# A transformer step written as one sequence, and a slot attention in which TensorE and the value rows carry the bias additions

### What does this kernel compute?

```python
# slot attention, per batch: slots (512 x 128), context k, v (154 x 128)
for _ in range(3):
    prev = slots
    q = _ln(slots, lnq_g, lnq_b) @ wq + bq
    logits = jnp.einsum('bnd,bkd->bnk', k, q) / scale
    attn = jax.nn.softmax(logits, axis=-1) + EPS_ATTN
    attn = attn / jnp.sum(attn, axis=1, keepdims=True)
    upd = jnp.einsum('bnk,bnd->bkd', attn, v)
    slots = upd @ wu + bu + prev
    h = _ln(slots, lnm_g, lnm_b) @ w1 + b1
    slots = jax.nn.gelu(h, approximate=False) @ w2 + b2 + slots
    slots = _ln(slots + x_cls[:, None, :], lnp_g, lnp_b)
```

```python
# transformer, 6 layers
xn = _adaln(x, noise_emb, n1_w[i], n1_b[i])
q, k, v = jnp.split(xn @ qkv_w[i].T, 3, axis=-1)      # q and k then take _rope
x = x + _attn(q, k, v, src_mask).reshape(B, L, D) @ so_w[i].T
xn = _adaln(x, noise_emb, n2_w[i], n2_b[i])
x = x + (attention of _rope(xn @ cq_w.T) over the 154 context rows) @ co_w[i].T
xn = _adaln(x, noise_emb, n3_w[i], n3_b[i])
h = jax.nn.gelu(xn @ f1_w[i].T + f1_b[i], approximate=False)
x = x + (h @ f2_w[i].T + f2_b[i])
```

### Which lines change?

In the slot attention the tile `prev` is gone. `bu` is added once to the rows `vwu` of the values times `wu`: the shares of one slot are divided by their sum (column 128 of `vwu`, which is 1), so the bias comes out whole. The class vector with `b2` enters the last product as one more matmul with one row of ones, in the same accumulation. VectorE adds to `slots` in place. In the transformer the plan, before made of 49 slots filled from tables and spread by a rule, is now one written sequence. The pieces are the same.

```diff
@@ -87,7 +87,7 @@
         cls_b2 = sb("cls_b2", [P, BATCH, D])
         c_sb = sb("c_sb", [P, BATCH, 2, D])
         slots = sb("slots", [P, TILES, D])
-        prev = sb("prev", [P, TILES, D])
+        ones = sb("ones", [1, P])
         c_xh = sb("c_xh", [P, 2 * BATCH, D])
         c_mv = sb("c_mv", [P, 2 * BATCH, 2])
         c_rstd = sb("c_rstd", [P, 2 * BATCH])
@@ -129,8 +129,8 @@
             "ctx_aggr", "x_aggr", "c_rstd_done", "x_rstd_done", "ctx_done")
         x_normal, sigma_ready, bias_ready, neg_ready, exp_done = mem.sems(
             "x_normal", "sigma_ready", "bias_ready", "neg_ready", "exp_done")
-        share_ready, attn_ready, mass_ready, prev_ready, gain_done = mem.sems(
-            "share_ready", "attn_ready", "mass_ready", "prev_ready", "gain_done")
+        share_ready, attn_ready, mass_ready, bias_folded, gain_done = mem.sems(
+            "share_ready", "attn_ready", "mass_ready", "bias_folded", "gain_done")
         out_ready, out_free, round_done, x_added, cls_ready = mem.sems(
             "out_ready", "out_free", "round_done", "x_added", "cls_ready")
 
@@ -196,6 +196,7 @@
         def _(pool):
             nc.gpsimd.memset(c_sb[:, :, 1, :], 0.0).then_inc(zeroed, 1)
             nc.gpsimd.memset(minus_half[:, :], -0.5).then_inc(ready, 1)
+            nc.gpsimd.memset(ones[:, :], 1.0).then_inc(cls_ready, 1)
             for b in NB:
                 nc.gpsimd.memset(vwu[b][:, 1, :], 0.0).then_inc(ready, 1)
             pool.wait_ge(ready, 1 + BATCH)
@@ -219,26 +220,22 @@
             pool.wait_ge(loaded_rows, 32)
             nc.gpsimd.tensor_tensor(cls_b2[:, :, :], cls_b2[:, :, :], over_tiles("b2", BATCH), ALU.add)\
                 .then_inc(cls_ready, 1)
-            pool.wait_ge(cls_ready, 1)
+            pool.wait_ge(cls_ready, 2)
+            bu = rows[:, ROWS_1["bu"], :]
+            for b in NB:
+                pool.wait_ge(l_free, setup_n(VALUES_U, b) + 1)
+                nc.gpsimd.tensor_tensor(vwu[b][:, 0, 0:D], vwu[b][:, 0, 0:D], bu, ALU.add)
+                nc.gpsimd.tensor_tensor(vwu[b][0:CTX - P, 1, 0:D], vwu[b][0:CTX - P, 1, 0:D], bu[0:CTX - P, :], ALU.add)\
+                    .then_inc(bias_folded, 1)
             with pool.Fori(0, ROUNDS) as r:
                 for b in NB:
                     n = ln_n(r, 0, b)
                     wait_apart(pool, aggr_done, n + 1, passed["pool"])
                     rstd_step(mv, rstd, b * QT, QT, n + 2).then_inc(rstd_done, 1)
                 for b in NB:
-                    pool.wait_ge(round_done, rb(r, b) + 1)
-                    nc.gpsimd.tensor_tensor(tiles(prev, b), tiles(slots, b), over_tiles("bu", QT), ALU.add)\
-                        .then_inc(prev_ready, 1)
-                for b in NB:
                     n = ln_n(r, 1, b)
                     wait_apart(pool, aggr_done, n + 1, passed["pool"])
                     rstd_step(mv, rstd, b * QT, QT, n + 2).then_inc(rstd_done, 1)
-                for b in NB:
-                    pool.wait_ge(u_free, rb(r, b) + 1)
-                    nc.gpsimd.tensor_tensor(tiles(prev, b), tiles(slots, b),
-                                            cls_b2[:, b:b + 1, :].broadcast_to([P, QT, D]), ALU.add)\
-                        .then_inc(prev_ready, 1)
-
                 def deviation(b):
                     n = ln_n(r, 2, b)
                     wait_apart(pool, aggr_done, n + 1, passed["pool"])
@@ -300,6 +297,7 @@
                 pe.wait_ge(l_free, l_n(r, before, b) + 1)
                 mm(out[:, :], w[:, W_1[name], :], turned[b][:, :], start=True, stop=True).then_inc(l_ready, 1)
 
+            pe.wait_ge(cls_ready, 2)
             with pe.Fori(0, ROUNDS) as r:
                 for pair in (NB[0:2], NB[2:4]):
                     for b in pair:
@@ -316,6 +314,7 @@
                         last.then_inc(s_ready, 1)
                 for b in NB:
                     pe.wait_ge(attn_ready, rb(r, b) + 1)
+                    pe.wait_ge(bias_folded, b + 1)
                     if b == 1:
                         pe.wait_ge(exp_done, rb(r, 3) + 1)
                     if b >= 2:
@@ -334,8 +333,9 @@
                     for b in pair:
                         pe.wait_ge(l_free, l_n(r, HIDDEN, b) + 1)
                         for t in range(QT):
+                            mm(out_ps(b)[:, t * P:(t + 1) * P], ones[:, :], cls_b2[0:1, b, :], start=True, stop=False)
                             last = mm(out_ps(b)[:, t * P:(t + 1) * P], hid[b][:, t * P:(t + 1) * P],
-                                      w[:, W_1["w2"], :], start=True, stop=True)
+                                      w[:, W_1["w2"], :], start=False, stop=True)
                         last.then_inc(out_ready, 1)
 
         @block.scalar
@@ -457,7 +457,6 @@
 
                 def add_update(b):
                     dve.wait_ge(u_ready, rb(r, b) + 1)
-                    dve.wait_ge(prev_ready, r * (2 * BATCH) + b + 1)
                     for t in range(QT):
                         last = nc.vector.reciprocal(mass[:, b, t:t + 1], u_bank(b)[:, t // 2, (t % 2) * (D + 1) + D:
                                                                              (t % 2 + 1) * (D + 1)])
@@ -467,13 +466,12 @@
                         c = b * QT + t
                         last = nc.vector.scalar_tensor_tensor(
                             out=slots[:, c, :], in0=u_bank(b)[:, t // 2, (t % 2) * (D + 1):(t % 2) * (D + 1) + D],
-                            scalar=mass[:, b, t:t + 1], in1=prev[:, c, :], op0=ALU.mult, op1=ALU.add)
+                            scalar=mass[:, b, t:t + 1], in1=slots[:, c, :], op0=ALU.mult, op1=ALU.add)
                     last.then_inc(u_free, 1)
 
                 def add_out(b):
                     dve.wait_ge(out_ready, rb(r, b) + 1)
-                    dve.wait_ge(prev_ready, r * (2 * BATCH) + BATCH + b + 1)
-                    nc.vector.tensor_tensor(flat(slots, b), out_ps(b), flat(prev, b), ALU.add).then_inc(out_free, 1)
+                    nc.vector.tensor_tensor(flat(slots, b), out_ps(b), flat(slots, b), ALU.add).then_inc(out_free, 1)
 
                 staggered(stats_of(0, round_done), normalise_slots(0))
                 staggered(maxima, shares)
@@ -523,88 +521,39 @@
 
 
 
-MAX_SLOTS = [
...
-CROSS_MAX_SLOTS = [
...
-B_SCORE_SLOTS = [
...
-D_SCORE_SLOTS = [
...
-B_PV_SLOTS = [
...
-B_COPY_SLOTS = [
...
-B_NORM_SLOTS = [
...
-D_PV_SLOTS = [
...
-D_NORM_SLOTS = [
...
-TIMES = {
-    "R": {"read_q": 35, "read_k": 38},
-    "C": {"attT": 0, "proj": 1, "stats": 2, "ck": 3, "ckr": 4, "apply": 4, "lnT": 6, "q": 7, "qr": 7, "send_k": 10,
-          "cv": 13, "send_q": 17, "weights": 19, "maxT": 28},
-    "E": {"attT": 8, "proj": 10, "stats": 11, "apply": 11, "bias": 13, "lnT": 14, "up0": 16, "up1": 16, "up2": 17,
-          "up3": 17, "down": 18, "weights": 19},
-    "A": {"weights": 1, "stats": 19, "apply": 24, "lnT": 25, "q": 26, "qr": 28, "k": 29, "kr": 31, "send_q": 33,
-          "send_k": 34, "v": 46},
-    "M": {"maxT": 43},
-}
+ORDER = """
+    M S C.attT M S C.ck S C.proj S*2 M*2 S*2 A.weights M C.stats M C.ckr M C.apply PV S*3 M*2 S*2 PV S M S C.lnT
+    S PV M*2 C.q C.qr S M*2 S*3 M*2 S M C.send_k E.attT OC M PV M*2 S*2 E.proj E.stats M S*2 PV S M*2 S*2
+    E.apply S PV M*2 E.bias S*2 PV S M S M*2 E.lnT C.cv S*2 M*2 N S M S*2 E.up0 M PV E.up1 CM*5 E.up2 CM*2 E.up3
+    CM OC CM*2 E.down CM S A.stats S PV S*2 CM M PV CM C.send_q S M S CM*2 S CM S CM S*2 CM S CM*2 A.apply S
+    PV*2 M S N CM A.lnT S*2 M*2 A.q OC S CM*2 S M PV S A.qr S*2 M C.maxT C.weights E.weights M*2 S*2 A.k S*2 PV
+    M S A.kr S*2 M*3 A.send_q PV M*2 DS M DS PV M DS M*2 OC M DS*2 M*2 DS N M DS*2 A.send_k DPV M DOC DS
+    R.read_q M DS N DS M*3 DS*2 DOC DPV DS M*3 DS DN M DS DOC DPV R.read_k M.maxT DS DN DS*3 DN DPV DOC A.v DN
+"""
+SERIES = {"S": ("B", "scores"), "DS": ("D", "scores"), "M": ("M", "max"), "CM": ("C", "max"), "PV": ("B", "pv"),
+          "DPV": ("D", "pv"), "OC": ("B", "copy"), "DOC": ("D", "copy"), "N": ("B", "norm"), "DN": ("D", "norm")}
 
 
 def transformer_plan():
 
-    plan = [[] for _ in range(49)]
-    put = lambda slot, *piece: plan[slot].append(piece)
-    for c in range(B_CHUNKS):
-        put(B_SCORE_SLOTS[c], "B", "scores", c)
-    for c in range(D_CHUNKS):
-        put(D_SCORE_SLOTS[c], "D", "scores", c)
-    for n in range(16):
-        put(B_PV_SLOTS[n], "B", "pv", n)
-        if n % 4 == 3:
-            put(B_COPY_SLOTS[n // 4], "B", "copy", n // 4)
-            put(B_NORM_SLOTS[n // 4], "B", "norm", n // 4)
-    for g in range(HG):
-        put(D_PV_SLOTS[g], "D", "pv", g)
-        put(D_PV_SLOTS[g], "D", "copy", g)
-        put(D_NORM_SLOTS[g], "D", "norm", g)
-    for f in range(64):
-        put(MAX_SLOTS[f], "M", "max", f)
-    for gr in range(len(CROSS_MAX) - 1):
-        put(CROSS_MAX_SLOTS[gr], "C", "max", gr)
-    for t, slots in TIMES.items():
-        for name, slot in slots.items():
-            put(slot, t, name, 0)
-    plan = [spread(slot) for slot in plan]
-
```

(66 more changed lines are left out.)

### Where does the old version spend its time?

One profiled execution on the slowest core, in us unless ns is written; L12 is line 12 of the kernel. 1 busy time (PEld: TensorE's weight loads), 2 busy tenths in 40 slices (PEclk: granted clock), 3 DMA queues, 4 the chain that ended last, 5 costly groups with the idle time before them and its releaser, 6 DMA issues. The chain is left out here.

```text
span 3115.7 us, 56464 instructions
## 1 busy us (share of the span) xinstructions
PE 2691.2 (86%) x15450; PEld 1191.3 (38%) x15451; DVE 2102.6 (67%) x5279; ACT 1608.6 (52%) x2817; POOL 680.5 (22%) x861
## 2 busy tenths in 40 slices
PE   5447936799999999999999999999999999997698
PEld 3324631233333433334333343333433334333266
DVE  7883346567777767777677776777767777753345
ACT  3221300446666656666566665666656666664244
POOL 3442131112212212122121222212222121211000
PEclk9777965879999999999999999999999999999789
DMA  0003032112212122121221212222121221210000
GB/s 33 0 0 133 27 99 55 42 28 73 65 49 66 46 72 62 51 66 47 73 61 52 63 48 74 56 57 62 50 74 55 58 62 49 70 29 23 6 20 24
DMA packets 82598, 162.00 MB, mean 52 GB/s; under 512 B 28374, under 2 KB 69170, under 8 KB 76754
## 3 DMA queue, kind: packets, MB, share of 16 engines
q1 hardware_dynamic: 81298, 156.49, 18.2%
q0 software_dynamic: 1024, 2.10, 0.2%
HBM read 119.95 MB, written 36.25 MB: 50 GB/s over the span
## 5 line engine op out<-in xcount | busy, mean ns | idle before, releaser
L1225 ACT ACTIVATE tf_probs<-tf_s_ps 128x512 f32<-128x512 f32 x2016 | 1123.8, 596 | 621.1 <-PE tf_s_ps L1136 467.2
L1312 DVE TENSOR_REDUCE tf_neg_maxM<-tf_m_ps 128x1 f32<-128x512 f32 x1536 | 985.7, 682 | 289.4 <-PE tf_m_ps L1108 288.1
L1136 PE MATMUL tf_s_ps<-tf_q_hat,tf_k_hat 76*128 76x512 bf16 x1536 | 583.5, 391 | 106.6 <-ACT tf_probs L1225 47.5
L1108 PE MATMUL tf_m_ps<-tf_k_hat,tf_q_hat 73*128 73x512 bf16 x1536 | 569.0, 395 | 46.7 <-DMA tf_k_hat<-tf_mask_rows 25.9
L1162 PE MATMUL tf_o_ps<-tf_probs,tf_v_aug 128*9 128x512 f32 x3072 | 415.5, 614 | 6.5 <-ACT tf_probs L1225 6.2
L1320 DVE TENSOR_REDUCE tf_neg_maxC<-tf_m_ps 128x3 f32<-128x480 f32 (+2 forms) x552 | 315.3, 612 | 39.7 <-PE tf_m_ps L1119 37.8
L1136 PEld LDWEIGHTS tf_s_ps<-tf_q_hat,tf_k_hat 76*128 76x128 bf16 x1536 | 149.4, 98 | 423.2 <-ACT tf_probs L1225 333.9
L1108 PEld LDWEIGHTS tf_m_ps<-tf_k_hat,tf_q_hat 73*128 73x128 bf16 x1536 | 146.5, 98 | 402.8 <-DVE tf_neg_maxM L1312 231.9
L1237 ACT ACTIVATE tf_o_sb<-tf_o_ps 128x512 f32<-128x512 f32 x192 | 114.5, 596 | 209.9 <-PE tf_o_ps L1172 156.5
L867 POOL TENSOR_TENSOR tf_roped<-tf_own,tf_partner 128x512 f32<-128x512 f32 (+1 forms) x96 | 103.6, 1079 | 471.4 <-DVE tf_partner L1295 471.4
L1119 PE MATMUL tf_m_ps<-tf_ck_hat,tf_cq_hat 73*128 73x160 bf16 x1536 | 182.0, 239 | 7.4 <-DMA tf_cq_hat<-tf_cq_rows 4.7
(11 more groups left out here) (339 smaller groups left out, 3516.2 us busy)
## 6 DMA issues: line engine op xcount, KB each, us to landing
tf_q_hat<-tf_q_rows SPq DMA_DIRECT2D x24, 1152.0 KB
tf_k_hat<-tf_k_rows SPq DMA_DIRECT2D x72, 384.0 KB
tf_cq_hat<-tf_cq_rows SPq DMA_DIRECT2D x24, 1152.0 KB
tf_q_rows<-tf_parts_q SPq DMA_DIRECT2D x24, 384.0 KB, 2.5
tf_k_rows<-tf_parts_k SPq DMA_DIRECT2D x24, 384.0 KB, 2.6
tf_cq_rows<-tf_parts_cq SPq DMA_DIRECT2D x24, 384.0 KB, 2.5
tf_ck_hat<-tf_ck_rows SPq DMA_DIRECT2D x72, 120.0 KB
moe_w_in<-in_m_in_dram SPq DMA_DIRECT2D x8, 512.0 KB, 6.7
```

What stands on the lines that cost most here:

```text
L1108: mm(m_banks[st.bank_of("M", piece)][:, :], q_hat[b][0:ROWS_MAX, head, q * P:(q + 1) * P], k_hat[b][0:ROWS_MAX, head, :], start=True, stop ...
L1136: last = mm(out[:, :], k_hat[b][0:ROWS_ALL, head, kt * P:(kt + 1) * P], q_hat[b][0:ROWS_ALL, head, :], start=True, stop=True)
L1225: nc.scalar.activation(probs[c % PROBS][:, :], s_banks[st.bank_of("S", piece)][:, :], ACT.Exp)\
L1312: nc.vector.tensor_reduce(neg_max["M"][:, piece[2]:piece[2] + 1], m_banks[st.bank_of("M", piece)][:, :], AX.X, ALU.max, negate=True).then_ ...
```

### What were the times without the change?

| | before |
|---|---|
| median of three runs, us | 3117.49 |
| lowest, us | 3109.86 |
| the profiled execution, us | 3117.48 |
| its span, us | 3115.7 |
| mean granted TensorE clock, share of full | 0.928 |
| TensorE (PE) busy, share of the span | 86% |
| VectorE (DVE) busy | 67% |
| ScalarE (ACT) busy | 52% |
| GpSimd (POOL) busy | 22% |

### What did the forecast say?

It took VectorE as busiest in the slot attention and order-dependent waits of a TensorE that looks 94% busy in the transformer; 9 + 36 = 45 us off 3117 gave 3072 us, range 3000 to 3122.

### Faster or slower?

Run time went down by 1.2%.

The changed kernel takes 3075.7 us (median of 4, 3071.0 to 3078.5) against 3113.9 us for the kernel before: a ratio of 0.988, 95% interval 0.9856 to 0.9904. The 3113.9 us are the median of four runs, one of which took 6375.76 us; the ratio leaves that slow run out, and the median of the other three is 3110.4 us. The forecast of 3072 us is met, but the two parts behind it are not, as the stages show.

A forecast was written before the change was run, and what follows sets the result against it.

The forecast's parts named there:

- the two parts behind it: Whole kernel: slot attention change at minus 9 us plus the transformer step's new order at minus 36 us.
- minus 9 us: Slot attention: about 15 us of VectorE time off the path, less 6 us for added products, other costs below 1 us.
- the price of the 48 added products: Slot attention, TensorE: as many small products as present, those busy 12.6 us; about half lands before add_out, 6 us.
- six blocks: Slot attention, VectorE: normalisations stretched beside GpSimd's additions, 3.87 us six times, 23 us; two thirds on the path, 15 us.
- 1.5 us a step: Transformer: new order takes away 7% of 21 us order-dependent waiting a step; 36 us in 24 steps.
- two waits of TensorE's weight loads: Transformer: weight loads idle 66.5 us for exponentials and 43.2 us for maxima, 110 us of 500, 21 us a step.
- a window of 500 us: Transformer: profile stretch with 431 exponentials, 84 to a step, read as 97 us a step.

### Why the prediction met the time and missed both of its parts

**The main cause of the measured 38 us is the new order of the transformer's step.** With the order alone, and the slot attention untouched, the kernel took 3042.0 us, 71 us less than before. A step takes 92.2 us instead of 95.4. The other half of the change then gives 34 us back, 25 to 28 of them seen in the slot attention's stage; the rest lies within the 23 us by which the transformer in this order differs from profile to profile.

**The slot attention was forecast at minus 9 us and costs about 28.** It ends at 259.5 us instead of 231.6. The step that failed was the price of the 48 added products, taken as equal to the present ones (12.6 us in all, half of it on the path). They have one row of weights and stand between products of 128 rows, and up to the end of the stage TensorE was busy 45 us more than before. Each change of row count costs 0.19 us; there are 8 to a batch, and inside the burst of these products the granted clock fell to half, where such a matmul starts 0.73 us after the last instead of 0.42, against 0.24 without a change and at full clock. With the same products on 128 rows of 1/128 TensorE was busy 9.9 us more than before, near the 12.6 forecast, and the stage ended at 232.2 us; with the one-row products grouped, 2 changes a batch, it ended at 233.6. So the alternation, with the half clock that came along, costs 26 to 27 us. The mean granted clock of the stage was 0.73, against 0.80 before, 0.81 with 128 rows and 0.79 grouped; how the sum divides between the change itself and the clock was not taken apart.

The Trainium skill, "TensorEngine Tiling (Array Packing)", Key Properties, says that changing the tiling mode drains TensorE; its list of configurations has modes of 128, 64 and 32 rows. The traces agree with that in kind, 0.19 us a change between 1 and 128 rows; no record names the mode. The transformer's matmuls of 73 and of 76 rows alternate in the kernel before with starts 0.22 us apart (1624.03, 1624.25 us in its timeline), which leaves no room for such a price, so not every change of row count costs it.

**GpSimd's additions did stretch VectorE, and taking away the bias block paid, while moving the class block to TensorE did not.** The forecast had VectorE losing 3.87 us in each of six blocks, two for each of the three rounds, with two thirds of it on the path, 2.6 us a block. With only the bias moved into the value rows, which takes away three of the blocks, the stage ended at 223.7 us, 8 to 12 us earlier, about 3 us a block: that price was right. With the class vector on TensorE as well, at its cheapest form of 128 rows, the stage ended at 232.2 us and lost those 8 us again, as VectorE stood 20.2 us for the longer product, not 3.6. What the class block's removal brings by itself, with no matmul in its place, was not measured. In the first round of the run with only the bias moved, VectorE began its additions at 74.82 us, 0.8 us after TensorE was through with both products at 73.98, so that block was not free there either.

The Trainium skill, "SBUF — State Buffer", section "SBUF: two separate sides", has the pair of ports that VectorE and GpSimd share as an exclusive lock for a whole instruction, against VectorE operations in a 2-port mode or with two SBUF inputs. This trace agrees in kind: four normalisations took 4.96 us beside GpSimd's 4.94, and 1.09 alone; no record names their mode.

**The order was forecast at 1.5 us a step and brought 3.2.** The forecast took 7% off two waits of TensorE's weight loads, for the exponentials and for the maxima, and made that the whole gain. Over 23 whole steps these waits did fall by 7%, from 22.3 to 20.7 us a step, but the 7% had no row behind it, so that agreement is luck. The step that failed is that the waits are all that the order changes. In the whole stage, 70.3 us shorter, TensorE's idle time fell by 32.7 us and its busy time for the same 13440 matmuls by 37.6; about 9 us go with the clock, an estimate from 253 us at half clock before and 234 after. VectorE's wait for the matmuls of the maxima fell from 11.9 to 9.1 us a step. Which of the moved pieces does it stays open. With only scores and maxima moved the kernel took 3232.0 us, with only the other pieces moved 3281.6 us, both slower than before: the two halves cost 119 and 168 us alone and bring 71 together, so this order is not a sum of its moves.

**So the sum was right by luck, by two errors against each other**: the slot attention came out 37 us above its forecast, the transformer 34 us below its own.

### What carries over to other kernels?

Where a change has two parts in different stages, take the starts of a few landmarks of each stage: the total says little, here minus 38 us from minus 71 and plus 34. A one-row matmul that adds a bias between matmuls of 128 rows was cheap here only with its rows filled (1/128 in each of 128) or grouped. Taking work from GpSimd beside VectorE paid where the work was gone for good, as with the bias folded into the value rows; where it came back as matmuls that VectorE waits for, the gain was lost. And read waits over whole steps: a window of 500 us put the two waits of the weight loads at 21.4 us a step, the 23 whole steps at 22.3.

### What did the runs show of the hardware that was not expected?

- One row and 128 rows alternating: two fp32 passes of 128 columns start 0.42 us after the last two at full clock, 0.22 where all have 128 rows. Grouped, one row and 128 rows take the same time.
- The granted clock fell to half (1.2 GHz) inside a burst of such alternating matmuls, 75.5 to 82.2 us, with TensorE shown busy for all 6.70 us. In the runs with 128 rows or grouped it stayed at 2.4 GHz through the same burst, which is shorter there. Why it fell stays open.
- TensorE's busy share of the transformer rose from 90.4% to 91.5% while its busy time for the same 13440 matmuls fell from 2278.6 to 2241.1 us.
- The transformer in one and the same order took 2441.5 to 2464.2 us in five traces, with 217 to 276 us of it at half clock.
